# Four fused layers on one core: another order of the first stage, and of two jobs of GpSimd

### Which function is being tuned?

```python
def attn_a(x):                       # 16 heads of 8 channels, 2048 rows
    qkv = x @ qkv_w.T + qkv_b
    q, k, v = heads(qkv)             # q and k are rotated by position (rope)
    attn = softmax(q @ k.T * 8 ** -0.5, axis=-1)
    return (attn @ v) @ proj_w.T + proj_b

x = x + attn_a(layernorm(x))         # the stage of the change, and the bulk of the time
x = x + ffn(layernorm(x))            # sigmoid gate, squared relu
x = x + linear_attn(layernorm(x))
x = x + ffn(layernorm(x))
```

### Which lines change?

In the first stage TensorE turns the last block of normalized x, and forms its k product, only behind the first score product of the first pass; the q products come one per even step, the turns of keys one per odd step, and the v products of blocks 1 to 3 only from step 7 on, among the turns of the second group of keys. Filler products (keep_busy) are put between. ScalarE's list follows the same order. The last block's turn uses another PSUM bank. GpSimd's first put_max stands ahead of three of the value biases. In the main loop GpSimd calls put_max ahead of scale_sums and add_proj.

```diff
+def xt_bank(i):
+    return B_OUT if i == CHUNKS - 1 else B_XT + i % 2
...
             # GpSimd
             add_value_bias(0)
-            add_value_bias(1)
             pool.wait_ge(q_split, 1)
             put_max(0)
-            add_value_bias(2)
-            add_value_bias(3)
+            for i in range(1, CHUNKS):
+                add_value_bias(i)
...
             for n in range(UNITS):
+                if CHUNKS + 3 <= n + 1 < UNITS:
+                    put_max(n + 1)
                 if n % QUADS == 0 and n > 0:
                     scale_sums(n // QUADS - 1)
                 if n % (2 * QUADS) == 1 and n > 1:
                     add_proj(n // (2 * QUADS) - 1)
-                if CHUNKS + 3 <= n + 1 < UNITS:
-                    put_max(n + 1)
...
             # ScalarE
             first_ht(0)
             apply_norm(1)
+            store_q(0)
             first_ht(1)
             apply_norm(2)
-            store_q(0)
+            store_k(1)
             first_ht(2)
-            store_k(1)
             repeats(0)
+            store_k(2)
+            first_keys(0)
+            store_v(0)
+            first_queries()
             apply_norm(3)
-            first_keys(0)
-            store_k(2)
-            first_queries()
+            repeats(1)
             first_ht(3)
             store_k(3)
-            store_v(0)
-            for i in range(1, CHUNKS):
-                repeats(i)
-                first_keys(i)
+            first_keys(1)
+            for i in range(1, CHUNKS - 1):
                 store_q(i)
+                repeats(i + 1)
+                first_keys(i + 1)
+            store_q(CHUNKS - 1)
+
+            def next_keys(i):
+                key = start_keys[i]
+                act.wait_ge(ring_s, ring(key))
+                keys_of(bank(key), *key[1:]).then_inc(ring_used, 1)
+
+            next_keys(0)
+            store_v(1)
+            next_keys(1)
+            for i in range(2, CHUNKS):
                 store_v(i)
+            for i in range(2, RING0):
+                next_keys(i)
...
-            for key in start_keys:
-                act.wait_ge(ring_s, ring(key))
-                keys_of(bank(key), *key[1:]).then_inc(ring_used, 1)
...
             # TensorE
             first_turn(0)
             keep_busy(4)
             qkv(0, 0)
+            qkv(0, 1)
             first_turn(1)
-            qkv(0, 1)
             qkv(1, 0)
-            qkv(0, 2)
             first_turn(2)
             qkv(2, 0)
-            first_turn(3)
             first_keys(0)
+            qkv(0, 2)
             first_queries()
-            qkv(3, 0)
+            pe.wait_ge(v_taken, 1)
+            keep_busy(4, B_V)
...
             pe.wait_ge(q0_s, 1)
-            pe.wait_ge(ht_s, CHUNKS)
+            pe.wait_ge(ht_s, CHUNKS - 1)
             for s in range(LEAD):
...
                 for pr in range(2):
                     max_scores(s, pr)
-                if s < STEPS - 1 and s > 0 and s % UT == 0:
+                if s == 0:
+                    first_turn(CHUNKS - 1)
+                    keep_busy(3, B_V)
+                    qkv(CHUNKS - 1, 0)
+                elif s < STEPS - 1 and s % UT == 0:
+                    keep_busy(2, B_V)
                     qkv(s // UT, 1)
-                    qkv(s // UT, 2)
-                elif s < STEPS - 2 and s % UT == 1:
+                elif s < STEPS - 1:
+                    keep_busy(2, B_V)
+                    if s == 1:
+                        pe.wait_ge(ht_s, CHUNKS)
                     first_keys(s // UT + 1)
                 elif s == STEPS - 1:
                     pe.wait_ge(k_taken, CHUNKS)
+                    turn_next()
+                    qkv(1, 2)
+                elif s == STEPS:
                     pe.wait_ge(q_taken, CHUNKS)
+                    turn_next()
+                    qkv(2, 2)
+                elif s == STEPS + 1:
+                    qkv(3, 2)
+                else:
                     pe.wait_ge(v_taken, CHUNKS)
-                    for _ in range(CHUNKS):
-                        turn_next()
+                    turn_next()
+                    turn_next()
```

More of the change, by code:

```diff
@@ L612, in first_ht @@
             def first_ht(i):
-                store_ht(i, ht0[:, 1 + i * CW:1 + (i + 1) * CW], B_XT + i % 2)
+                store_ht(i, ht0[:, 1 + i * CW:1 + (i + 1) * CW], xt_bank(i))
             act.memzero(vt[:, NT // 2:, :, :]).then_inc(zeros_s, 1)
@@ L839, in first_turn @@
             def first_turn(i):
-                turn_xn(i, B_XT + i % 2, i - 1)
+                turn_xn(i, xt_bank(i), i - 1)
             first_turn(0)
```

### What did one profiled run look like?

The page is one execution under the profiler, slowest core; times in us unless marked ns, Lnnn a source line. Parts: engine busy times, 40 slices in busy tenths (PEclk is TensorE's granted clock), DMA queues, the critical chain, the costliest instruction groups (busy, mean ns, idle before and its releaser), DMA issues. The chain is left out here.

```text
span 735.0 us, 18750 instructions
## 1 busy us (share of the span) xinstructions
PE 690.8 (94%) x7848; PEld 270.1 (37%) x7848; DVE 671.7 (91%) x808; ACT 626.5 (85%) x1160; POOL 188.1 (26%) x310
## 2 busy tenths in 40 slices
PE   8677999999999999999999999999999999998876
PEld 4452333333333333333333333333333333345654
DVE  7569999999998999999999999999999999875485
ACT  5546999999998999999999999999999999955345
POOL 6828735556012000300030003000300030221331
PEclk9788999999999999999999999999999999999999
DMA  4001212100000000000000000000000000000002
GB/s 125 8 1 33 48 40 49 23 16 17 17 16 17 15 16 17 17 15 16 17 16 15 17 17 16 16 16 16 17 15 17 17 16 9 8 2 1 1 1 58
DMA packets 50244, 14.92 MB, mean 20 GB/s; under 512 B 45680, under 2 KB 49904, under 8 KB 50160
## 3 DMA queue, kind: packets, MB, share of 16 engines
q1 hardware_dynamic: 50160, 13.72, 8.5%
HBM read 2.29 MB, written 1.05 MB: 5 GB/s over the span
## 5 line engine op out<-in xcount | busy, mean ns | idle before, releaser
L1273 DVE TENSOR_REDUCE mpart<-ps 128x2 f32<-128x1024 f32 x512 | 584.0, 1216 | 20.3 <-PE ps L874 20.1
L670 ACT ACTIVATE probs<-ps 128x512 f32<-128x512 f32 x1024 | 554.4, 595 | 36.9 <-PE ps L939 18.0
L889 PE MATMUL ps<-probs,vt 128*32 128x256 f32 x4096 | 327.4, 392 | 2.2 <-ACT kn_raw L659 2.1
L939 PE MATMUL ps<-qb,kb 64*128 64x256 bf16 x2048 | 204.1, 275 | 3.6 <-DMA qb<-qn_raw 2.4
L874 PE MATMUL ps<-kb,qa 64*128 64x512 bf16 x1024 | 198.7, 387 | 8.6 <-DVE mpart L1273 5.2
L939 PEld LDWEIGHTS ps<-qb,kb 64*128 64x128 bf16 x2048 | 60.0, 94 | 216.0 <-ACT probs L670 191.0
L889 PEld LDWEIGHTS ps<-probs,vt 128*32 128x32 f32 x4096 | 80.9, 108 | 135.3 <-issue 73.6
L486 POOL CAST qn_raw<-negm 128x8 bf16<-128x8 f32 x32 | 7.0, 220 | 328.2 <-DVE negm L1285 328.2
L874 PEld LDWEIGHTS ps<-kb,qa 64*128 64x128 bf16 x1024 | 49.4, 93 | 55.0 <-DVE mpart L1273 14.0
L518 POOL TENSOR_TENSOR rsum<-first_raw,negone 128x32 f32<-128x32 f32 x7 | 38.0, 5433 | 84.5 <-ACT first_raw L646 84.5
L808 PE MATMUL ps<-w,ht 128*128 128x128 f32 x96 | 16.8, 344 | 3.6 <-ACT ht L556 2.3
(11 more groups left out here) (123 smaller groups left out, 359.3 us busy)
## 6 DMA issues: line engine op xcount, KB each, us to landing
x<-x_dram SPq DMA_DIRECT2D x4, 256.0 KB, 5.8
qb<-qn_raw SPq DMA_TRANSPOSE x64, 2.3
out_dram<-x SPq DMA_DIRECT2D x4, 256.0 KB, 2.3
qa<-qn_raw SPq DMA_TRANSPOSE x62, 2.4
w<-w_dram SPq DMA_DIRECT2D x1, 641.0 KB, 7.3
kb<-kn_raw SPq DMA_TRANSPOSE x32, 2.4
w<-w_dram SPq DMA_DIRECT2D x1, 384.0 KB, 5.2
kc<-k_dram SPq DMA_DIRECT2D x1, 192.0 KB, 2.8
```

Of the source, the lines that this page charges most:

```text
L670: act.activation(probs[:, j % PROBS, :], ps[:, bank(key), :], ACT.Exp, scale=SCALE).then_inc(ring_used, 1)
L889: last = pe.matmul(ps[32 * h:32 * h + 32, B_OUT, cols], vt[:, 2 * s + half, HQ * quad_of(n) + h, :], probs[:, j % PROBS, half * QW:(half + ...
L939: last = pe.matmul(ps[:, bank(key), half * QW:(half + 1) * QW], kb[rows, 2 * quad_of(n) + h // 2, tile * P:(tile + 1) * P], qb[rows, n % 2 ...
L1273: dve.tensor_reduce(mpart[:, n % 2, t, 2 * pr:2 * pr + 2, j], ps[:, B_PAIR + 2 * pr:B_PAIR + 2 * pr + 2, :], AX.X, ALU.max).then_inc(pair_ ...
```

### How long did it take before?

| What | Before |
|---|---|
| median of 3 executions | 737.19 us (736.59 to 739.13) |
| profiled execution | 736.86 us, its span 735.0 us |
| TensorE matmuls busy | 690.8 us, 94% |
| VectorE busy | 671.7 us, 91% |
| of it the reductions of line 1273 | 584.0 us, 512 of 1216 ns, 20.3 us idle before them |
| ScalarE busy | 626.5 us, 85% |
| of it the exponents of line 670 | 554.4 us, 1024 of 595 ns, 36.9 us idle before them |
| GpSimd busy | 188.1 us, 26% |
| TensorE's granted clock, 26.2 to 54.2 us | 0.70 of full |
| TensorE's granted clock, 140 to 600 us | 1.00 of full |

### Faster or slower?

Run time went down by 0.92%.

The changed kernel takes 730.42 us as the median of 4 executions (730.14 to 731.0), the kernel before 737.5 us beside it; the ratio is 0.9908, with a 95% interval from 0.989 to 0.9926. That is 7.1 us faster, or 0.9%, inside the predicted range of 723.5 to 732.5 us.

What follows compares the result with a forecast made beforehand. VectorE, reducing 512 score products to row maxima, was taken to bound the kernel. From 737.2 us, 6 us for the first stage and 3 us for the main loop came off, giving 728.0 us, 8 times in 10 between 723.5 and 732.5.

Steps and rivals of the forecast that it cites:

- The first reduction: First stage: VectorE's first reduction comes 3 us earlier, since block 3's turn and k product no longer precede it.
- 5 us of VectorE's 9.3 us of idle time: First unit's sixteen reductions: some 5 us of 9.3 us idle, put down to TensorE's order, goes.
- the term for what is given back: Steps after the first stage's gain: moved v products and last key turns take back about 2 us.
- 6 us were forecast for the first stage: First stage's sum: 3 us from the earlier first reduction, some 5 us of idle time, about 2 us taken back.
- the main loop's term: GpSimd writes maxima before scaling sums: the wait goes in the six units that have both, about 3 us.
- The strongest way to a slower kernel: Products between steps hold TensorE, no first-stage gain; later scaling delays the attention result's turn 1 us per unit: about 740 us.

### Why was the prediction nearly right, and which step failed?

The main cause of the gain is the first stage. With its part of the change alone the kernel took 730.92 us beside 736.72 us of the kernel before, 5.8 us of the 7.1. The changed order and the filler products in it let VectorE, whose reductions set the pace of 18.3 us a unit, finish the first unit's maxima at 45.99 us instead of 54.19. Of these 8.2 us, 3.6 are left at the ninth unit.

- The first reduction was said to come 3 us earlier, and 5 us of VectorE's 9.3 us of idle time in the first unit to go. It came 2.6 us earlier (23.97 us against 26.59), and 5.6 us went: sixteen reductions of 18.3 us now take 22.0 us instead of 27.6. This step held in size, but the reason given covers only about half of the 5.6 us. The prediction spoke of the order alone and not of the clock. Without the filler products that the change puts between the steps, the same order brought the first maxima to 48.74 us, 24.8 us behind the first reduction, with a granted clock of 0.73 in place of 1.00. In these traces the order is worth 5.45 us of the 8.2, the fillers 2.75.
- The page "TensorE: Matmul & The Clock Gate" of the Trainium skill (Part 1) says that "the default state is throttled, and activity releases the throttle". The trace agrees: 0.69 of full speed in this stretch before, 1.00 with the fillers, 0.73 without them.
- A step that failed is the term for what is given back: about 2 us, by the moved v products and the last key turns. 4.7 us were given back, mostly elsewhere. Up to the second unit's maxima 0.9 us went, with gaps of 0.44 and 0.70 us ahead of VectorE's reductions where the second pass starts; ahead of the longer gap the granted clock was 0.57 (56 to 60 us), and the trace of the kernel with the changed first stage alone, with 1.00 there, lacks that gap and has its second maxima at 65.09 us instead of 65.89. Up to the third unit's maxima another 3.8 us went, in the DMA queue: it issues eight key tiles from 58.88 to 70.95 us, and the second unit's maxima, written at 66.14 us, are turned only behind them. TensorE waited 2.75 us, and behind the wait its clock fell to 0.50. With these tiles partly moved behind the maxima, the two units stood 18.32 us apart instead of 22.11, the clock stayed at 1.00 there, and the kernel took 727.11 us; the same edit in the kernel before changed nothing (ratio 1.0001, 0.9984 to 1.0018). So the first stage was moved up against a limit that had been just out of sight, and that the change moved up less: the second lot of these tiles starts only 5.7 us earlier, since GpSimd now has one more value bias to add between the first maxima and the keys. So the moved v products may cost time through GpSimd and the queue (their biases take 5.8 us behind the first maxima, where 3.3 us were left before); that share was not tested by itself.
- That 6 us were forecast for the first stage, and 5.8 us measured with it alone, is luck. In the trace of that kernel 3.0 us of the 5.8 are there at the ninth unit; 1.4 come in the main loop, where the late write costs less behind the new first stage; and 1.4 come behind the last unit, where the forecast had nothing; a stretch there has a granted clock of 1.00 instead of 0.72, for a cause that stays open.
- The other step that failed is the size of the main loop's term: 0.54 us of VectorE's idle time, read at one unit, was multiplied by six units to 3 us. The late write does not cost that much each time. In the kernel before it cost 1.07, 0.21 and 0.45 us at the first three of the six places and nothing at the last three, 1.7 us in sum; the new order alone took 734.78 us, 1.9 us less than before (interval 0.7 to 3.2). Beside the new first stage the trace leaves it 0.3 us. So 9 us were forecast and 7.1 measured, inside the range. A reading of the same wait at each of its six places, all of which the trace held, would have shown it.
- Why the cost fades was not tested. What the rows show is that TensorE's wait for these queries falls from 1.00 us in the first such unit to 0.57 in the second, and is 0.22 us in the first one of the kernel with the new first stage alone, though the write starts 2.45 us behind the unit's maxima each time.
- The strongest way to a slower kernel was that the products between the steps hold TensorE, and that the turn of the attention result waits for the later scaling. Neither came: the first maxima are 8.2 us earlier, and the scaling ends at 224.6 us, ahead of the turn at 226.21.

### What carries over to other kernels?

An engine's work moved earlier meets the next thing in line: before pricing such a move, read what the queue, or the engine behind it, is doing at the new time, whether it stood ready with time to spare or only just, and whether it moves up by as much. A wait of TensorE can cost more than its length: here one of 2.75 us was followed by a stretch at half the clock, and 3.8 us were lost. A wait that repeats is read at every place where it stands, since one place times the count can be several times too much. When TensorE's work is thinned out by a reordering, look at the granted clock of the stretch and test fillers separately, since they and the order shorten the same rows.

### What did the runs show of the hardware that was not expected?

The times of the kernel before go with its granted clock. In 29 executions of it, a mean clock of 0.975 goes with spans of 736.5 to 737.7 us, and one of 0.982 to 0.984 with 732.8 to 734.1 us. Its own first stage and the two kernels with the same first stage have their first maxima at 54.19, 55.15 and 56.73 us, with clocks of 0.69, 0.64 and 0.66 in that stretch; the three traced kernels with fillers have them at 45.99, 46.00 and 46.07 us. The times spread likewise, 734.65 to 739.51 us in 13 executions of the kernel before, 730.14 to 731.0 us in 4 of the changed one. Without the fillers the changed kernel spreads over 730.39 to 735.69 us in 7 executions, so the fillers bought steadiness too.

1.3 us of the gain lie behind the last unit's maxima, where both kernels run the same code. VectorE's rows of one product there (timeline, the kernel before and then the kernel after):

```profile
657.03 0.69 DVE L1344 SCALAR_TENSOR_TENSOR kn_raw<-qn_raw,ps 128x512 f32<-128x512 f32 x1 [1.43 <-PE ps L972]
```

```profile
650.33 0.69 DVE L1378 SCALAR_TENSOR_TENSOR kn_raw<-qn_raw,ps 128x512 f32<-128x512 f32 x1 [0.29 <-PE ps L989]
```

Ahead of them, behind a wait of 1.6 us on TensorE that both kernels have, the clock of the kernel before fell, and that of the kernel after did not (windows of the two, each starting 15 us behind the last unit's maxima):

```profile
646.00:652.00 6.00, 4.99 (x37) 2.61 (x38) 4.31 (x14) 2.18 (x5) 0.61 (x2) 0.72 0.02 4
```

```profile
640.64:646.64 6.00, 5.00 (x43) 3.02 (x44) 4.50 (x14) 3.10 (x6) 0.82 (x2) 1.00 0.01 4
```

In windows of 6 us at the same distance, the two other kernels with the old first stage show 0.72 as well, but so does the changed kernel with the reordered queue; the one with the first stage alone and the one without fillers show 1.00. From the last maxima to the end the four kernels with 0.72 take 103.9 to 104.2 us, the three with 1.00 take 102.6. Since a kernel with the whole change in it shows 0.72 too, these 1.3 us are not put down to the change. Whether they follow from the moment at which the wait falls was not tried.
